# Graph attention and two graph convolutions in one kernel: x in quarters from two queues, the first adjacency chunk in column halves

## The chip, the cores and the metric

The kernel runs on one core of a Trainium2 chip. The metric is the device time of one execution in microseconds. The kernel before took 716.37 us (median of 3 runs, 716.34 to 716.73).

## The reference

Inputs: x (4096 x 128, f32), a 0/1 adjacency matrix adj (4096 x 4096, f32, about 0.1% ones and the diagonal), weights of an attention layer with four heads of 32 features, a second feature matrix x2 (4096 x 128), and the weights of two small three-layer networks.

```python
hp = (h @ W).reshape(n, H, FH)                      # h = x
s = jnp.einsum('nhf,hf->hn', hp, a_src)
d = jnp.einsum('nhf,hf->hn', hp, a_dst)
e = jax.nn.leaky_relu(s[:, :, None] + d[:, None, :], 0.2)
e = jnp.where(adj[None, :, :] > 0, e, -jnp.inf)
out = elu(einsum('hij,jhf->ihf', softmax(e, axis=2), hp))
x = layernorm(x + out)
# then, for (x, W1, b1) and (x2, W2, b2): ax = adj @ x; h = ax + (1 + eps) * ax;
# three times h = relu(h @ W[i].T + b[i]); both merged by Wm, bm
x = layernorm(x + merged)
```

## The kernel before

**Attention.** The 4096 rows are worked on in 8 chunks of 512 (four row tiles of 128, K = 4). The exponential of a leaky ReLU is one of two products of a row factor and a column factor, depending on whether s + d is positive. So for each chunk n and each step c (8 steps of 512 neighbours, in each step 16 pairs of a neighbour tile k and a head h) the kernel makes a 0/1 tile "s + d > 0" in fp8, ands it with the turned adjacency, and multiplies it on TensorE with operands (`parts`) that hold the exponentials and the projected features. ScalarE makes the first of the 16 comparisons of a step (`greater`, line 787), VectorE the rest (line 1178); how many is `ACT_STEPS` = 9, and in chunk 0 `ACT_FIRST[c]`. VectorE then ands the step's tile with the mask (`mask_group`, line 1160). The tiles lie in a ring of four; both makers wait on `b_used` until TensorE has used the place. TensorE multiplies per step 16 groups of four matmuls with the ring (line 638) and two with the bare mask (line 648); the latter also make adj @ x2, in chunk 0 only from step `X2_FROM` on, where the earlier steps' share is added (line 611). At a chunk's end ScalarE and VectorE copy the sums out of PSUM (`evacuate`, lines 845 and 1133); TensorE starts a tile of the next chunk when that tile is copied. ScalarE does so before step 2 of chunk 1 and before step 3 later. After the eighth chunk come the two networks, which the change does not touch.

**Adjacency.** POOL issues the loads, as they cast f32 to fp8: four transfers of 32 partitions for each row tile, into `mask`, which has eight tiles, the lower four for even chunks and the upper four for odd ones. VectorE turns each tile by 32x32 blocks into `maskT` (`turn`, line 1028), for the next chunk at the end of steps 4 to 7. SP stores each turned chunk to memory for the networks (`mask_words`).

**The opening.** SP loads W, `a`, then x in two halves of four transfers (line 365), then the networks' weights. TensorE turns x (`turn_x`, line 554; ScalarE copies even groups to `xT`, VectorE odd ones), multiplies it with W and the attention vectors (`project`, line 576), ScalarE copies the product (line 769) and VectorE takes d and s and a maximum from it (`projected`, lines 1002 to 1005). Order on TensorE: groups 0 to 3 turned, projections 0 and 1, groups 4 to 7 turned, projections 2 to 7, then the first chunk's scores (line 593), the weights turned (599), the score columns turned (603). ScalarE copies the first scores to `s_all` (783), makes two exponentials of d (801, 802), copies the weights (804), does two comparisons, then the first halves of operands 0 and 1 (`first_parts`, 794), then the other ten comparisons of step 0. VectorE finds the maximum of d; POOL reduces it over partitions (498); VectorE subtracts it (1036), scales the exponentials (1041, 1042) and makes the operands: `product(j)` (1049, 1051), and after ScalarE's part `second_parts(j)` (1059). The products 2 to 7, x2's maximum, scaling and splitting (1067 to 1081, 821) and the turns are put between the steps of chunk 0 by `open_stage` and `feed_first_chunk`.

`xT` lies in the upper four mask tiles, `x2raw` in the lower four, so that x2 is loaded when chunk 0 is turned, and chunk 1's adjacency when xT has been used.

Order of POOL's queue: identity, wait for x's first half, chunk 0 (16 transfers), all-reduce of the maximum, wait for the first scores and for x2, chunk 1 (16), all-reduce of x2's maximum, wait for `x2_second`, chunk 2.

```python
pool.wait_ge(x_landed[0], 16 * NB)
load_chunk(0)
pool.wait_ge(top_ready, 1)
pool.partition_all_reduce(topall[:], top[:], P, RMAX).then_inc(topall_ready, 1)
pool.wait_ge(s_first_sums, 1)
pool.wait_ge(x2_landed, 16 * NB)
load_chunk(1)
```

## Time and profile before

| | us |
|---|---|
| median of 3 runs | 716.37 |
| profiled execution | 716.45 |
| its span | 714.6 |
| TensorE busy | 669.9 (94%) |
| VectorE busy | 531.8 (74%) |
| ScalarE busy | 523.5 (73%) |
| POOL busy | 220.1 (31%) |

The span is the time from the first to the last instruction; every time below counts from its start. Busy time is not a bound by itself: the engines are needed unevenly, so stretches are read one by one. A row of a timeline gives start, length, engine, line, operation, and in brackets the idle time before it with what ended it. Neighbouring rows can overlap by a tenth of a microsecond, as the end of one instruction lies beyond the start of the next. PE is TensorE, ACT ScalarE, DVE VectorE.

### The profile page before, as it was taken

How to read it: one execution, taken by the hardware profiler on the slowest of the kernel's cores; microseconds unless marked ns; L12 is line 12 of the kernel's file. 1: busy time of each engine (PE TensorE's matmuls, PEld its weight loads, DVE VectorE, ACT ScalarE, POOL GpSimd, SP SyncE). 2: the span in 40 equal slices, each digit the busy share in tenths (PEclk: the TensorE clock that was granted, in tenths of full speed). 3: DMA queues.
4: the chain of work that ended last, by engine and by line, in shares of the span. 5: the costliest groups of instructions: out<-in, count | busy, mean ns of one | idle time of the engine just before them, and what ended most of it. 6: DMA issues, size and time to landing. Idle time of an engine off the chain costs nothing.

```text
span 714.6 us, 17165 instructions
## 1 busy us (share of the span) xinstructions
PE 669.9 (94%) x7127; PEld 552.0 (77%) x7127; DVE 531.8 (74%) x889; ACT 523.5 (73%) x744; POOL 220.1 (31%) x237
## 2 busy tenths in 40 slices
PE   4547999999999999999999999999999999999995
PEld 4447998998999999999999999999984444444443
DVE  2999989999998999899899899989877011111104
ACT  2799999999989989999998999999632232222232
POOL 4014523557547419408434141440511000000000
PEclk9968999999999999999999999999999999999999
DMA  8979999419609706903940110000015022444001
GB/s 177 100 154 210 106 194 145 46 49 195 70 2 230 80 4 194 108 12 122 144 47 18 44 17 1 2 10 23 2 48 218 16 69 108 147 148 142 6 16 30
DMA packets 47464, 61.70 MB, mean 86 GB/s; under 512 B 22944, under 2 KB 40992, under 8 KB 44960
## 3 DMA queue, kind: packets, MB, share of 16 engines
q0 software_dynamic: 18432, 16.79, 25.2%
q1 hardware_dynamic: 28768, 43.73, 19.9%
q8 instruction: 56, 0.92, 0.5%
q10 hardware_dynamic: 192, 0.13, 0.1%
q14 instruction: 16, 0.13, 0.1%
HBM read 94.11 MB, written 16.84 MB: 155 GB/s over the span
## 4 chain that ended last, share of the span: by engine, by line
PE 76%; ACT 20%; issue 1%; DVE 1%; DMA 1%; SPq 0%; DVEq 0%; ACTq 0%
PE ps L638 26%; PE ps L648 24%; ACT ring L787 17%; PE ps L683 16%; PE ps L665 5%; PE ps L673 2%; PE ps L576 1%; ACT parts L794 1%; DMA xs<-in_x_dram 1%; PE ps L554 1%; ACT parts L821 0%; PE ps L593 0%; PE ps L719 0%; PE ps L725 0%; ACT s_all L783 0%
## 5 line engine op out<-in xcount | busy, mean ns | idle before, releaser
L787 ACT ACTIVATE ring<-s_all,dbig 128x512 fp8e4<-128x512 f32 x589 | 431.2, 857 | 24.3 <-PE ps L638 24.3
L638 PE MATMUL ps<-parts,ring 128*128 128x132 f16 x4096 | 415.2, 223 | 24.8 <-DVE ring L1160 22.5
L648 PE MATMUL ps<-parts,maskT 128*128 128x260 f16 (+1 forms) x2048 | 387.2, 270 | 0.0
L638 PEld LDWEIGHTS ps<-parts,ring 128*128 128x128 fp8e4 x4096 | 323.9, 98 | 50.9 <-issue 25.7
L1178 DVE TENSOR_SCALAR ring<-s_all,dneg 128x512 uint8<-128x512 f32 x435 | 227.3, 619 | 14.3 <-PE ps L638 14.2
L648 PEld LDWEIGHTS ps<-parts,maskT 128*128 128x128 fp8e4 x2048 | 162.4, 98 | 0.0
L1160 DVE TENSOR_TENSOR ring<-ring,maskT 128x2048 int32<-128x2048 int32 x64 | 149.7, 2341 | 3.2 <-ACT ring L787 3.2
L492 POOL DMA_DIRECT2D mask<-in_adj_dram x128 | 79.7, 638 | 65.1 <-DMA mask<-in_L_gnn_x_dram 24.0
L1289 DVE TENSOR_TENSOR sums<-ps,xs 128x512 f32<-128x512 f32 x7 | 4.8, 692 | 119.5 <-PE ps L673 119.5
L683 PE MATMUL ps<-maskT,mask 128*128 128x512 fp8e4 x384 | 90.0, 387 | 0.0
L683 PEld LDWEIGHTS ps<-maskT,mask 128*128 128x128 f16 x384 | 36.8, 96 | 52.9 <-issue 8.0
L908 ACT ACTIVATE s_all<-ps,bias 128x512 f32<-128x512 f32 x36 | 24.7, 687 | 47.9 <-PE ps L665 47.9
L310 POOL TENSOR_TENSOR sums<-sums 128x264 f32<-128x264 f32 x29 | 23.7, 846 | 103.4 <-ACT sums L845 72.3
L333 POOL TENSOR_TENSOR sums<-sums,rden 128x512 f32<-128x512 f32 (+1 forms) x8 | 7.8, 969 | 134.8 <-DVE rden L1146 134.8
L665 PE MATMUL ps<-s_all,wt 128*128 128x512 f32 x84 | 39.6, 594 | 1.5 <-ACT s_all L920 1.5
L1028 DVE STREAM_TRANSPOSE maskT<-mask 128x1024 int32<-128x1024 int32 x32 | 39.4, 1231 | 0.1
L683 PE MATMUL ps<-ring,mask 128*128 128x512 fp8e4 x128 | 30.9, 387 | 0.0
L911 ACT ACTIVATE std<-moments,ln_eps 128x4 f32<-128x4 f32 x6 | 1.8, 297 | 36.5 <-DVE moments L1297 36.5
L665 PEld LDWEIGHTS ps<-s_all,wt 128*128 128x128 f32 x84 | 15.7, 188 | 15.7 <-issue 8.5
L683 PEld LDWEIGHTS ps<-ring,mask 128*128 128x128 f16 x128 | 12.3, 96 | 19.0 <-issue 5.1
L1133 DVE COPY sums<-ps 128x392 f32<-128x392 f32 x32 | 16.8, 563 | 10.2 <-PE ps L648 10.2
L532 POOL TENSOR_TENSOR xs<-xs,sums 128x512 f32<-128x512 f32 (+1 forms) x8 | 22.4, 2805 | 4.9 <-ACT sums L839 3.6
(133 smaller groups left out, 365.4 us busy)
## 6 DMA issues: line engine op xcount, KB each, us to landing
mask<-in_adj_dram POOLq DMA_DIRECT2D x128, 128.0 KB, 13.7
mask_words<-maskT SPq DMA_DIRECT2D x6, 2048.0 KB, 7.4
maskT<-mask_words SPq DMA_DIRECT2D x4, 2048.0 KB, 8.5
s_all<-s_rows SPq DMA_DIRECT2D x7, 1024.0 KB, 9.3
ring<-mask_words SPq DMA_DIRECT2D x2, 2048.0 KB, 10.6
xs<-in_x_dram SPq DMA_DIRECT2D x8, 256.0 KB, 6.8
mask<-in_L_gnn_x_dram SPq DMA_DIRECT2D x4, 512.0 KB, 7.9
x_sums<-x_turned_sums SPq DMA_DIRECT2D x128, 16.0 KB, 3.3
```

The lines of the kernel that those rows point to most:

```text
L310: last = eng.tensor_tensor(full[:, t, :, 0:4:2, :], full[:, t, :, 0:4:2, :], full[:, t, :, 1:4:2, :], ALU.add)
L492: pool.dma_start(mask[b * Q:(b + 1) * Q, n % 2 * K + t, :].rearrange("w (b j) -> w b j", b=NB), adj_v[n, t, b]).then_inc(adj_landed[n % 2 ...
L532: pool.tensor_tensor(rows_of(xs, n, tiles), rows_of(xs, n, tiles), neg[:, t0:t1], ALU.add).then_inc(combined, 1)
L638: mm = pe.matmul(ps[:, bank, at:at + HB], ringf8[:, c % RING, h, cols, k], head_parts[:, c * K + k, h], start=(c == 0 and k == 0 and (h == ...
L648: mm = pe.matmul(ps[:, 2 * t + 1, HB:HB + width], maskTf8[:, par, c, cols, k], z_x2_part[:, c * K + k, r, 0:width], start=False, stop=done ...
L665: pe.matmul(ps[:, 4 + q, :], wt[:, q * L + l, :], hid[:, 2 * q + l % 2, :], start=True, stop=True).then_inc(mlp_done, 1)
L683: mm = pe.matmul(ps[:, 2 * par, :], ypart[:, c, q, k, :], masks[:, c, :, k], start=(c == 0 and k == 0 and q == 0), stop=(c == NC - 1 and k ...
L787: return act.activation(ringf8[:, c % RING, h, :, k], s_all[:, par, h, :], ACT.Relu, bias=dbig[:, c * K + k, h:h + 1], scale=STEP_GAIN, sa ...
L908: act.activation(hid[:, 2 * q + (l + 1) % 2, :], ps[:, 4 + q, :], ACT.Relu, bias=bias[:, q * L + l:q * L + l + 1]).then_inc(hid_ready, 1)
L1028: dve.transpose(maskT[:, par, :, t * P:(t + 1) * P].rearrange("p c (b i) -> p b c i", b=NB), mask[:, par * K + t, :].bitcast(I32).rearrang ...
L1160: dve.tensor_tensor(ring[:, c % RING], ring[:, c % RING], maskT[:, par, c:c + 1, :].to_broadcast([P, H, CH]), ALU.bitwise_and).then_inc(b_ ...
L1178: last = dve.tensor_scalar(ring8[:, c % RING, h, :, k], s_all[:, par, h, :], dneg[:, c * K + k, h:h + 1], MASK_BYTE, ALU.is_gt, ALU.mult)
```

## The change

1. x is loaded in four quarters (two groups each). SP issues the blocks 0 and 2 of each, ScalarE's queue the blocks 1 and 3. SP's first quarter stands before W and `a`; the networks' weights wait for the last quarter. TensorE turns groups 0 and 1, 2 and 3, projects 0 and 1, turns 4 and 5, projects 2 and 3, turns 6 and 7, projects 4 to 7. Ahead of that it runs ten matmuls on the identity (`keep_warm`).
2. Chunk 0's adjacency is loaded in column halves: the columns of steps 0 to 3 after x's third quarter, the others after the all-reduce of d's maximum; VectorE turns the halves apart (`turn_first`), the second ones at steps 3 and 4.
3. `x2raw` lies in the upper mask tiles and is loaded when xT is no longer used. Chunks 0, 1, 3, 5, 7 use the lower mask tiles, chunks 2, 4, 6 the upper ones. Chunk 1's load stands behind the all-reduce of x2's maximum, and each of its tiles waits for the turn of chunk 0's tile.
4. On ScalarE the exponentials come before the copy of the first scores, and operands 0 and 1 before the comparisons of step 0. `ACT_FIRST` and `X2_FROM` have new values, and the small jobs of chunk 0 stand at other steps.
5. `w_src_all` lies in `third_part`.

```diff
-ACT_FIRST = (12, 10, 11, 11, 11, 11, 9, 10)
-X2_FROM = 4
+ACT_FIRST = (11, 12, 11, 11, 11, 11, 8, 10)
+X2_FROM = 3
+X_PARTS = 4
+WARM_OPENING = 10
...
-        x2raw = mask[:, 0:K, :].rearrange("p s j -> p (s j)").bitcast(F32).rearrange("p (t f) -> p t f", f=F)
+        x2raw = mask[:, K:2 * K, :].rearrange("p s j -> p (s j)").bitcast(F32).rearrange("p (t f) -> p t f", f=F)
...
+        def slots_of(par, n):
+
+            return 0 if (isinstance(n, int) and n == 0) or par == 1 else K
+
+        def load_x(eng, q, blocks):
+
+            for b in blocks:
+                eng.dma_start(xs[b * Q:(b + 1) * Q, q * NT // X_PARTS:(q + 1) * NT // X_PARTS, :].rearrange(
+                    "p (c k) f -> p c (k f)", k=K),
+                    x_v[b, :, q * NC // X_PARTS:(q + 1) * NC // X_PARTS]).then_inc(x_landed[q], 16)
...
+            load_x(sp, 0, (0, 2))
             sp.dma_start(wext[:, 0:F], w).then_inc(w_landed, 16)
             sp.dma_start(a_all, a.partition_broadcast(P)).then_inc(w_landed, 16)
...
+            for q in range(1, X_PARTS):
+                load_x(sp, q, (0, 2))
+            sp.wait_ge(x_landed[X_PARTS - 1], 16 * NB)
...
-            sp.wait_ge(turned, K)
+            sp.wait_ge(xw_sums, NC)
+            sp.wait_ge(s_first_sums, 1)
             for b in (0, 2, 1, 3):
                 sp.dma_start(x2raw[b * Q:(b + 1) * Q, :, :].rearrange("p (c k) f -> p c (k f)", k=K),
...
+            def load_first_half(half):
+
+                js = slice(half * JB // 2, (half + 1) * JB // 2)
+                for t in range(K):
+                    for b in (0, 2, 1, 3):
+                        pool.dma_start(mask[b * Q:(b + 1) * Q, t, :].rearrange("w (b j) -> w b j", b=NB)[:, :, js],
+                                       adj_v[0, t, b][:, :, js]).then_inc(
+                                           (adj_first if half == 0 else adj_landed)[t], 16)
+
             def load_chunk(n):
 
                 for t in range(K):
-                    if n >= 2:
+                    if n == 1:
+                        pool.wait_ge(turned, t + 1)
+                    if n > 2:
                         pool.wait_ge(turned, (n - 2) * K + t + 1)
...
-            pool.wait_ge(x_landed[0], 16 * NB)
-            load_chunk(0)
+            pool.wait_ge(x_landed[X_PARTS - 2], 16 * NB)
+            load_first_half(0)
             pool.wait_ge(top_ready, 1)
             pool.partition_all_reduce(topall[:], top[:], P, RMAX).then_inc(topall_ready, 1)
-            pool.wait_ge(s_first_sums, 1)
-            pool.wait_ge(x2_landed, 16 * NB)
-            load_chunk(1)
+            load_first_half(1)
             pool.wait_ge(x2_top, 1)
             pool.partition_all_reduce(x2top[:, 1:2], x2top[:, 0:1], P, RMAX).then_inc(x2_topall, 1)
+            load_chunk(1)
...
+            def keep_warm(count, bank):
+
+                for _ in range(count):
+                    pe.matmul(ps[:, bank, 0:P], ident[:], ident[:], start=True, stop=True)
+
             pe.wait_ge(ident_ready, 1)
+            keep_warm(WARM_OPENING, 7)
             pe.wait_ge(x_landed[0], 16 * NB)
-            turn_x(range(NC // 2))
+            turn_x(range(2))
+            pe.wait_ge(x_landed[1], 16 * NB)
+            turn_x(range(2, 4))
             pe.wait_ge(w_src_ready, 1)
             project(range(2))
-            pe.wait_ge(x_landed[1], 16 * NB)
-            turn_x(range(NC // 2, NC))
-            project(range(2, NC))
+            pe.wait_ge(x_landed[2], 16 * NB)
+            turn_x(range(4, 6))
+            project(range(2, 4))
+            pe.wait_ge(x_landed[3], 16 * NB)
+            turn_x(range(6, 8))
+            project(range(4, NC))
...
+            for q in range(X_PARTS):
+                load_x(act, q, (1, 3))
+
...
             projected(1)
             turned_x(4)
+            projected(2)
+            projected(3)
             turned_x(6)
-            for g in range(2, NC):
+            for g in range(4, NC):
                 projected(g)
-            act.wait_ge(s_first_sums, 1)
-            act.activation(s_all[:, 0, :, :], ps[:, 0:H, :], ACT.Copy).then_inc(s_first, 1)
...
                 act.activation(vz[:, 1], d_cols[:], ACT.Exp, scale=SLOPE).then_inc(vz_ready, 1)
+                act.wait_ge(s_first_sums, 1)
+                act.activation(s_all[:, 0, :, :], ps[:, 0:H, :], ACT.Copy).then_inc(s_first, 1)
+                for j in range(2):
+                    first_parts(j)
...
-                for k, h in steps[0:2]:
-                    greater(0, 0, 0, k, h)
-                for j in range(2):
-                    first_parts(j)
-                for k, h in steps[2:act_count(0, 0)]:
+                for k, h in steps[:act_count(0, 0)]:
...
             projected(1)
             turned_x(5)
+            projected(2)
+            projected(3)
             turned_x(7)
...
+            def turn_first(half, t):
+
+                dve.wait_ge((adj_first if half == 0 else adj_landed)[t], 16 * NB)
+                cs = slice(half * NC // 2, (half + 1) * NC // 2)
+                dve.transpose(
+                    maskT[:, 0, cs, t * P:(t + 1) * P].rearrange("p c (b i) -> p b c i", b=NB),
+                    mask[:, t, :].bitcast(I32).rearrange("p (b c w) -> p b c w", b=NB, w=Q)[:, :, cs]
+                ).then_inc(turned_first if half == 0 else turned, 1)
...
                 product(0)
                 product(1)
+                turn_first(0, 2)
+                turn_first(0, 3)
                 dve.wait_ge(s_turned, 1)
                 dve.tensor_copy(s_rows[:], ps[:, 6, 0:P]).then_inc(s_row_ready, 1)
-                turn(0, 0, 2)
                 second_parts(0)
                 second_parts(1)
-                turn(0, 0, 3)
...
+                if c == 1:
+                    second_parts(2)
+                    second_parts(3)
+                    x2_maximum()
                 if c == 2:
-                    second_parts(2)
-                    x2_maximum()
-                    product(5)
-                    second_parts(3)
-                if c == 3:
                     second_parts(4)
                     x2_scales()
+                    product(5)
+                if c == 3:
+                    turn_first(1, 0)
+                    turn_first(1, 1)
                     product(6)
                     x2_rest()
+                if c == 4:
+                    turn_first(1, 2)
+                    second_parts(5)
+                    turn_first(1, 3)
                     product(7)
```

## Rows read from the trace of the kernel before

**Rows 1.** The chain that ended last, by engine.
```profile
PE 76%; ACT 20%; issue 1%; DVE 1%; DMA 1%; SPq 0%; DVEq 0%; ACTq 0%
```
**Rows 2.** Windows: stretch, then busy us of each engine, clock, DMA share, GB/s.
```profile
core 0: us, PE busy (x) PEld busy (x) DVE busy (x) ACT busy (x) POOL busy (x), PEclk, DMA share, GB/s
86.00:146.00 60.00, 58.45 (x759) 54.89 (x757) 55.82 (x79) 60.00 (x87) 19.79 (x24) 1.00 0.85 121
146.00:206.00 60.00, 59.23 (x769) 55.62 (x767) 59.64 (x86) 58.15 (x83) 34.15 (x30) 1.00 0.56 94
```
**Rows 3.** Timeline of PE: start, length, what, idle time before it.
```profile
10.10 3.64 PE L554 MATMUL ps<-ident,xs 128*128 128x128 f32 x16 [10.10 <-DMA xs<-in_x_dram]
...
16.30 1.91 PE L554 MATMUL ps<-ident,xs 128*128 128x128 f32 x16
18.05 5.73 PE L576 MATMUL ps<-wext,mask 128*128 128x136 f32 x48
23.61 3.60 PE L593 MATMUL ps<-mask,sums 128*128 128x512 f32 x8
...
64.00 0.60 PE L638 MATMUL ps<-parts,ring 128*128 128x132 f16 x4 [5.02 <-DVE ring L1160]
...
116.62 0.40 PE L638 MATMUL ps<-parts,ring 128*128 128x132 f16 x4 [1.55 <-ACT sums L845]
```
**Rows 4.** Chain in order of time: start, length, what; last line: ACT's timeline.
```profile
27.24 1.88 ACT s_all L783
...
31.74 1.06 ACT parts L794
...
33.97 6.68 ACT ring L787 x10
...
116.14 0.39 ACT sums L845 x2
...
33.88 14.34 ACT L787 ACTIVATE ring<-s_all,dbig 128x512 fp8e4<-128x512 f32 x20
```
**Rows 5.** x's transfers, issue and time to landing; traffic of 5.6 to 9.3 us.
```profile
L365 SPq DMA_DIRECT2D xs<-in_x_dram x2: 432/432/432, 2.6 to 3.1; - x2
...
DMA to landing us min/median/max: 5.5/6.2/6.9
...
L365 SPq DMA_DIRECT2D xs<-in_x_dram x2: 529/543/557, 4.5 to 5.1; - x2
...
DMA to landing us min/median/max: 7.8/8.7/9.7
...
q1 hardware_dynamic: 516, 0.93, 103.8%
```
**Rows 6.** Adjacency issues and last landing; traffic of 16 to 34 and 40 to 48 us.
```profile
10.27 8.89 POOL L492 DMA_DIRECT2D mask<-in_adj_dram  x16 [8.54 <-DMA xs<-in_x_dram]
...
L492 POOL DMA_DIRECT2D mask<-in_adj_dram x5: 604/614/624, 16.4 to 18.5; - x5
DMA to landing us min/median/max: 14.6/15.7/17.4
...
q0 software_dynamic: 2058, 1.87, 111.4%
...
q1 hardware_dynamic: 958, 1.86, 107.3%
```
**Rows 7.** Timeline of DVE, opening and chunk 0.
```profile
24.68 0.68 DVE L1005 TENSOR_REDUCE top_xw<-maskT 128x1 f32<-128x512 f32 x1
...
26.22 1.25 DVE L1028 STREAM_TRANSPOSE maskT<-mask 128x1024 int32<-128x1024 int32 x1
27.39 0.25 DVE L1036 TENSOR_TENSOR d_cols<-d_cols,topall 128x128 f32<-128x128 f32 x1
...
31.57 1.22 DVE L1051 TENSOR_TENSOR sums<-maskT,sums 128x1024 f32<-128x1024 f32 x1
...
34.07 2.38 DVE L1059 TENSOR_TENSOR parts<-sums,parts 128x1056 f16<-128x1056 f32 x2
...
59.62 2.11 DVE L1178 TENSOR_SCALAR ring<-s_all,dneg 128x512 uint8<-128x512 f32 x5
```
**Rows 8.** Window in which the clock fell.
```profile
62.00:64.00 2.00, 0.00 (x1) 0.03 (x1) 2.00 (x2) 2.00 (x4) 0.00 (x0) 0.79 1.07 111
```

More of the change, by code:

```diff
@@ L166, in gat_gin_resnorm_kernel @@
         s_v = s_dram.rearrange("c h k i -> (c h k) i")
-        x_landed = [sem(f"x_landed{half}") for half in range(2)]
+        x_landed = [sem(f"x_landed{q}") for q in range(X_PARTS)]
         w_landed = sem("w_landed")
@@ L172, in gat_gin_resnorm_kernel @@
         x2_landed = sem("x2_landed")
+        adj_first = [sem(f"adj_first{t}") for t in range(K)]
         adj_landed = [sem(f"adj_landed{r}") for r in range(2 * K)]
@@ L1012, in _ @@
             turned_x(5)
+            projected(2)
+            projected(3)
             turned_x(7)
-            for g in range(2, NC):
+            for g in range(4, NC):
                 projected(g)
@@ L1025, in turn @@
             def turn(n, par, t):
[L1027 removed]
+                slot = slots_of(par, n) + t
+                dve.wait_ge(adj_landed[slot], n * (8 * NB) + (24 * NB if par == 1 else 0))
                 dve.transpose(
                     maskT[:, par, :, t * P:(t + 1) * P].rearrange("p c (b i) -> p b c i", b=NB),
[L1030 removed]
+                    mask[:, slot, :].bitcast(I32).rearrange("p (b c w) -> p b c w", b=NB, w=Q)
                 ).then_inc(turned, 1)
[L1033 removed]
+            def turn_first(half, t):
[5 more added lines that the diff above has]
+                ).then_inc(turned_first if half == 0 else turned, 1)
+            turn_first(0, 0)
             dve.wait_ge(topall_ready, 1)
@@ L1038, in _ @@
             link(dve.reciprocal(hscale[:], topall[:, H:H + 1]))
-            turn(0, 0, 1)
+            turn_first(0, 1)
             dve.wait_ge(vz_ready, 2)
@@ L1173, in compare @@
                         dve.wait_ge(*s_there(n, par))
-                        dve.wait_ge(turned, n * K + K)
+                        if first:
+                            dve.wait_ge(turned_first, K)
+                        else:
+                            dve.wait_ge(turned, n * K + K)
+                    if first and c == NC // 2 + 1:
+                        dve.wait_ge(turned, K)
                     if first and c == 1:
```

28 lines of the change are left out of this document (10 added, 18 removed).

## The prediction

> **What bounds the kernel now.** I read the shares of the chain that ended last first, because they say which engine set the end. TensorE holds 76% of it and ScalarE 20% [rows 1]: ScalarE's share lies at the beginning and TensorE's after it. The windows say where the hand-over is. From 86 to 146 us ScalarE is busy 60.00 of 60.00 us and TensorE 58.45; from 146 to 206 us TensorE is busy 59.23 and ScalarE 58.15 [rows 2]. After that TensorE has no gap until the attention ends. So an edit in the opening is worth what it moves the stream of ScalarE, up to the second attention chunk, as long as TensorE is not late by itself.
>
> The timeline of TensorE shows its three holes before that: 10.10 us until x has landed, 5.02 us before 64.00 and 1.55 us before 116.62 [rows 3]. The last one is the decisive one. Chunk 0's sums were complete at 116.62 - 1.55 = 115.07 us, but ScalarE copied them out only at 116.14, after its comparisons for two steps of chunk 1 [rows 3, 4]. ScalarE works without a pause from 27.24, the copy of the first scores, to that evacuation [rows 4]. Its work in between (85 comparisons of chunk 0, 18 of chunk 1, eight operand copies, x2's part, the weights) is the same in number before and after: the new list, 11+12+11+11+11+11+8+10, is 85, as the old one. What has to be found is therefore when the stream starts and whether it gets new holes.
>
> The profiled execution took 716.45 us, its span is 714.6 us, so 1.85 us lie around it; it stands 0.08 us above the median of the three runs, 716.37.
>
> **x by quarters from two queues.** Before, the fourth x transfer (the first half complete) was issued at 3.1 us and took 6.9 us: 9.97. The eighth was issued at 5.05 and took 9.7: 14.75 [rows 5]. While x streams, 0.93 MB move in 3.7 us [rows 5], that is 250 GB/s, and the engines' share is full (103.8%). The second queue therefore does not raise that rate; it brings the first bytes of x forward, since x now goes ahead of W and a. Each quarter is 0.52 MB, 2.1 us at 250 GB/s. I start the flow at about 2.5 us, because ScalarE's own issues come behind its table load, and add the lag of one to two us seen before between bytes moved and the fourth transfer's landing. That gives quarter 0 at 6.6 us, quarter 1 (with W and a, 0.19 MB) at 8.8, range 7.5 to 10, then 10.9 and 13.0. The early end is the flow without ScalarE's delay, the late end x at the old 9.97.
>
> The Trainium skill, page "DMA: Bandwidth & Descriptors", section "Issuing engines are not separate DMA queues", says that starting transfers from several engines saves sequencer time only, as all use the same 16 engines. The full share in rows 5 agrees. By that rule, without my earlier start of the flow, quarter 1 would be at about 10 and the forecast 1.2 us later.
>
> **TensorE's opening.** At full clock one group of four transposes costs 1.91 / 4 = 0.48 us and one group of projections 5.56 / 6 = 0.93 (5.73 is the row with the last one's tail); the first 16 transposes took 3.64, as the clock was low [rows 3]. The ten matmuls of keep_warm run before x is there, as soon as the identity is made, and cost nothing; whether they raise the clock I bound by the same row: nothing, if the clock is low through quarter 1, costs 2 to 3 groups' doubling, 1.8 us; I take it as raised. From 8.8: groups 2 and 3 to 9.75, projections 0 and 1 to 11.6, groups 4 and 5 to 12.55, projections 2 and 3 to 14.4, groups 6 and 7 to 15.35. Here the new order has a hole. projection 4 needs all turned copies, and VectorE now has projected(2) and projected(3) in front of turned_x(7). VectorE needs 0.93 us for each (0.68 of it the reduction in rows 7, the rest two short copies): they end at 15.05 and 15.97, turned_x(7) at 16.65. TensorE loses 1.3 us. Then projections 4 to 7 to 20.35, and the first scores (3.45 us, rows 3) at 23.8. Before they were at 27.22, so 3.4 earlier.
>
> VectorE's last projected() ends at 20.35 + 0.6 + 0.95 = 21.9, before at 24.68 + 0.68 = 25.36 [rows 7]. Then the small operations on d (about 0.7), the all-reduce on POOL, and the subtraction that gives exp_ready. From the last projection to that subtraction's end there were 27.60 - 25.36 = 2.3 us, with a whole turn of 1.25 in it [rows 7]. The new turn is half as large, 0.65 us as an estimate by its elements, so between 1.6 and 2.3 us remain; I take 1.95, as how much of the all-reduce the turn hid is not seen. exp_ready comes at 23.85. The all-reduce must not wait for POOL: POOL's sixteen issues take 8.89 us [rows 6] and now start at quarter 2, 10.9, and end at 19.8, before top_ready at 22.6. If x were 3 us later it would wait.
>
> **ScalarE's stream.** The exponentials now stand ahead of the score copy: 23.85 to 24.35, copy 1.88 to 26.2. VectorE: exp_ready 23.85, two short operations and the second half turn to about 25.1, the two scalings 0.65, product 0 1.3 to 27.05, product 1 to 28.3 [1.22 each in rows 7, plus the column copy]. So ScalarE waits 0.85 for product 0 and 0.2 for product 1, copies it to 29.4 (1.06, rows 4) and the weights to 30.35. Before, ScalarE had filled that wait with the weights and two comparisons: its second operand copy ended at 33.97 with ten of twelve comparisons to go [rows 4]. One comparison costs 14.34 / 20 = 0.717 [rows 4]. For equal work the stream is at 30.35 + 12 x 0.717 against 33.97 + 10 x 0.717, so 3.62 - 1.43 = 2.2 us earlier. From the early start of 3.4 us, 1.2 are given back to these waits.
>
> With the rest of the stream unchanged in amount, the evacuation at 116.14 comes at 113.9, TensorE enters chunk 1 2.2 us earlier, and all after it keeps this distance: **716.45 - 2.2 = 714.25, on the median's scale 714.2 us**. The order of first_parts and x2's copy among the steps changes nothing in the sum. X2_FROM = 3 moves 32 of the short x2 matmuls into a wider step and costs TensorE about as much as it saves.
>
> **Adjacency by column halves: what can be late.** POOL issues 16 transfers with half the data, then after the all-reduce 16 more (8.89 us more of POOL, to about 33, behind which only x2's all-reduce waits, which is wanted at about 51). The DVE turns are halved, so eight cost what four did. The question is when the first half has landed. Before, the last tile landed at 18.5 + 17.4 = 35.9 us; the traffic runs at 1.87 MB in 18 us, 104 GB/s written, so a transfer of 128 KB occupies the engines for 1.25 us, and sixteen 20 us [rows 6]. Half transfers cost between 0.63 us (by bytes) and 1.25 us (by the piece). x's and x2's packets are 2 KB, like the new ones' reads: 958 packets in 8 us [rows 6], 0.134 us each per engine, which would make a half transfer (8 packets per engine) 1.07 us; but those write 2 KB too. I take 0.7, nearest to bytes, as the writes here are 512 B. First work from about 12, the rest of x 1.0 us, the weights' 0.5 MB (issued once x is in; 2.1 at x's rate, more for their 512 B rows) 2.7, then 16 x 0.7 = 11: the first half lands at 27. VectorE wants its last tile at 28.95. Until ScalarE would notice there is more: after the turns come the score rows 0.2, two second parts 2.4, five comparisons 2.1, three products 3.7 [rows 7], which ends at 37.9, and ScalarE wants the last product at 30.35 + 11 x 0.717 + 2 = 40.2. So 2.3 us of slack: landing by 31.2 costs nothing, each us after it costs one.
>
> x2 (2.1 MB, 9 us at the 233 GB/s of rows 6) is now issued at about 24 and shares the engines with the second halves (11 us). It is wanted at about 44 and lands at 24 + 2 + 9 + 9 = 44 by equal shares; up to 2 us of lateness fall into VectorE's reserve. The second halves are wanted at about 62. Chunk 1's adjacency now goes where chunk 0's lay, and each tile waits for turned: tiles 0 and 1 from 62, tiles 2 and 3 from about 72 and 74. Chunk 0's mask store (2 MB) joins at 74 instead of 50. Tile 0 has its landing 7 to 9 us after its issue and is wanted at 76; tile 3 lands by 62 + 1.5 + 20 + 6 = 89.5 and is wanted at 97. Behind these waits on POOL stands only the load of chunk 2, wanted beyond 140. Cost 0; without the 7 us of reserve each us would stop VectorE, and through the masks TensorE.
>
> **TensorE's clock at the boundary.** The mask that ended the 5.02 us hole at 64.00 follows ScalarE's third step: 30.35 + 34 x 0.717 + 2.9 = 57.7, plus 2.3 for the mask, about 60.2, nearly 4 us earlier. TensorE is packed from there and would finish chunk 0 1.7 us further ahead of ScalarE than before: the hole of 1.55 becomes about 3.3 us. In the hole before 64.00 the clock fell at 63.2 (0.79 as the mean of 62 to 64), 4.2 us after the last matmul; after 1.55 us of idling it stayed at full [rows 3, 8]. 3.3 lies between; I take it as staying.
>
> **Rivals.**
> - *The halves cost by the piece* (slower side). Place: adj_first[3] ahead of turn_first(0, 3). For it: nothing in the page shows a 2 KB read at the pace of bytes, and the x2 row says 1.07. Against: those rows write four times as much. At 1.25 us each the first half lands at 15.7 + 20 = 35.7; less 31.2 that is 4.5 us: 718.7. At 1.07 it lands at 32.8: 715.8. It decides from 0.97 us per transfer on. The skill's page "DMA: Bandwidth & Descriptors", section "Rules for kernel authors", wants small transfers coalesced and calls those under 64 KB mostly overhead. A half writes just 64 KB; that rule speaks for this rival.
> - *Half of the gain goes to TensorE's clock or x*. The clock stays low in the opening (+1.8), or x's first half is not earlier (+1.2), or the 3.3 us hole drops the clock and TensorE runs half of chunk 1's first step at low pace (a step is 7.4 us at full clock; about +2.7, less its 60 - 59.23 = 0.77 us of idling in 146 to 206 [rows 2], so +2). Each gives 715.4 to 716.4.
> - *More gain*: quarter 1 at 7.5 and an all-reduce that was hidden by the old turn: 1.3 + 0.35 earlier, 712.6.
> - *The quarters do nothing at all*, since ScalarE's stream starts where the projections let it: then 716.4. The rows speak against it, as TensorE's first 27 us are packed from x's landing on.
>
> **How the numbers follow.** Forecast (713.2 to 715.4) 0.46, more gain 0.13, half or all of the gain lost (715.4 to 717.0) 0.24, halves by the piece 0.17 (a third of it ends within 0.2% of before). What a measurement here can tell from no change is 0.2%, 1.4 us: under 714.9 is faster, over 717.8 slower. Faster: 0.13 and most of the forecast, 0.55. Slower 0.15, the rest 0.30. The range goes from 712.5 to 718.0: up to the lower part of the slower rival and down to the larger gain.
>
> **What would show it.** First transposes at about 6.6 us and matmuls of 0.48 us per group; a hole of 1.3 us before projection 4; the score copy at 24.4 instead of 27.24; no idle time of VectorE before turn_first(0, 2) or (0, 3), where the rival has 4 to 7 us; ScalarE's first evacuation at about 113.9, with TensorE's hole before it at 3.3 us and its clock at 1.00. The forecast is wrong if ScalarE's stream shows a hole of over 1 us between 30 and 114 us, or if TensorE has no hole at the end of chunk 0.

## The result, and the profile after

The changed kernel takes **719.99 us** (median of 5 runs, 719.39 to 720.79). The kernel before took 716.34 us beside it (5 runs, 715.54 to 716.73), so the ratio is 1.0056 with a 95% interval of 1.0045 to 1.0067. The forecast was 714.2 us and the range ended at 718.0: the change is slower by 3.6 us, not faster by 2.2, and the prediction was wrong in sign and outside its range. The profiled execution took 720.53 us with a span of 718.7, 4.1 us more than the 714.6 of before.

The chain that ended last still belongs to TensorE and ScalarE, but "issue", time in which an engine waited for nothing that the profile shows, has doubled its share of [rows 1]:

```profile
PE 82%; ACT 12%; DVE 2%; issue 2%; DMA 1%; SPq 0%; DVEq 0%; POOL 0%; ACTq 0%
3.06 6.89 DMA xs<-in_x_dram
...
24.38 4.72 issue
```

(After: the chain's shares, then two of its pieces in order of time: start, length, what.) The first piece is the second quarter of x, the other a gap of 4.72 us right after VectorE's `top` was ready. POOL's timeline says whose gap it is:

```profile
12.49 8.91 POOL L506 DMA_DIRECT2D mask<-in_adj_dram  x16 [10.76 <-DMA xs<-in_x_dram]
29.10 0.39 POOL L525 PARTITION_ALL_REDUCE topall<-top  x1 [7.70 <-issue]
29.38 8.84 POOL L506 DMA_DIRECT2D mask<-in_adj_dram  x16
54.55 1.95 POOL L528 PARTITION_ALL_REDUCE x2top<-x2top  x1 [16.33 <-DVE x2top L1120]
...
L525 POOLq MODIFY_POOL_CONFIG  x2: 119/119/119, 21.3 to 21.4; - x2
```

(After: POOL's timeline, then the row of the all-reduce's line for its sequencer: count, ns, first and last start.) POOL's sixteen issues end at 21.40. As they end, its sequencer executes two instructions called MODIFY_POOL_CONFIG, and the all-reduce starts only at 29.10, 7.70 us after the last issue, although `top` was there at 24.37. The second all-reduce, at 54.55, has no such pair ahead of it and starts as soon as its input is there.

VectorE and ScalarE wait for that result:

```profile
8.97 0.29 DVE L1022 TENSOR_TENSOR sums<-wext,sums 128x128 f32<-128x128 f32 x1 [8.97 <-DMA sums<-in_L_gnn_a_dram]
...
23.99 0.38 DVE L1064 TENSOR_REDUCE top<-d_cols 128x4 f32<-128x128 f32 x1
...
29.53 0.29 DVE L1089 TENSOR_TENSOR d_cols<-d_cols,topall 128x128 f32<-128x128 f32 x1 [4.28 <-POOL topall L525]
...
33.87 1.29 DVE L1081 STREAM_TRANSPOSE maskT<-mask 128x512 int32<-128x512 int32 x2
...
29.86 0.31 ACT L841 ACTIVATE sums<-d_cols 128x128 f32<-128x128 f32 x1 [7.14 <-DVE d_cols L1089]
...
30.27 1.86 ACT L844 ACTIVATE s_all<-ps 128x2048 f32<-128x2048 f32 x1
32.83 2.30 ACT L834 ACTIVATE parts<-sums 128x1056 f16<-128x1056 f32 x2 [0.70 <-DVE sums L1102]
35.04 1.01 ACT L848 ACTIVATE wt<-ps 128x1024 f32<-128x1024 f32 x1
...
119.45 1.65 ACT L886 ACTIVATE sums<-ps 128x396 f32<-128x396 f32 x4
```

(After: the timelines of DVE and ACT.) `top` is complete at 23.99 + 0.38 = 24.37. ScalarE's stream begins at 29.86 instead of the 23.85 of the prediction, and the evacuation of chunk 0's sums comes at 119.45 against 116.14 in [rows 4]. The turn at 33.87 has no bracket: VectorE never waited for the adjacency's first half in this execution.

TensorE's timeline after, with the windows of the chunk boundary (busy us of each engine, granted clock, DMA share, GB/s):

```profile
1.78 3.95 PE L610 MATMUL ps<-ident 128*128 128x128 f32 x20 [1.78 <-POOL ident L498]
5.58 1.04 PE L580 MATMUL ps<-ident,xs 128*128 128x128 f32 x8
9.99 1.09 PE L580 MATMUL ps<-ident,xs 128*128 128x128 f32 x8 [3.38 <-DMA xs<-in_x_dram]
10.96 2.12 PE L602 MATMUL ps<-wext,mask 128*128 128x136 f32 x16
...
18.13 3.94 PE L602 MATMUL ps<-wext,mask 128*128 128x136 f32 x32 [1.46 <-DVE mask L1035]
...
120.09 0.40 PE L675 MATMUL ps<-parts,ring 128*128 128x132 f16 x4 [3.09 <-ACT sums L886]
...
118.00:120.00 2.00, 0.00 (x0) 0.00 (x0) 1.97 (x5) 2.00 (x5) 0.00 (x0) 1.00 1.11 103
120.00:121.00 1.00, 0.91 (x12) 0.90 (x13) 1.00 (x4) 1.00 (x4) 0.00 (x0) 0.96 1.11 103
121.00:122.00 1.00, 1.00 (x9) 0.80 (x8) 1.00 (x4) 1.00 (x3) 0.00 (x0) 0.50 1.12 104
122.00:124.00 2.00, 2.00 (x16) 1.73 (x15) 2.00 (x2) 2.00 (x4) 0.00 (x0) 0.50 1.16 108
124.00:126.00 2.00, 2.00 (x27) 1.86 (x25) 2.00 (x7) 2.00 (x5) 0.00 (x0) 0.92 1.22 112
```

**Where the 4.1 us are.** TensorE enters chunk 1 at 120.09 instead of 116.62 [rows 3]: 3.47 us. The other 0.6 come behind it. At 120.9, though the matmuls had resumed 0.8 us before, the clock fell to 0.50, which is the lower of its two levels (1.2 GHz), and stayed there for about 3.4 us by the windows (0.1 before 121, 3.0 to 124, 0.3 behind it); I put its cost at 1.7 us, half of that. As TensorE was then later against the others, a hole of 0.77 us that the kernel before has ahead of chunk 2 (at 176.81) is gone, which gives part of it back. (An f32 matmul that is not a transpose shows as two in these rows: the x20 of the first are the ten of `keep_warm`.)

### The profile page after: what moved, and what is told of

The parts are those of the page before. It is cut to its first block, busy times and chain, and to the rows that moved or that the text cites. A ratio compares the mean times of both kernels' runs of the same rounds, so it can differ in the third digit from the quotient of the medians.

```text
span 718.7 us, 17168 instructions
## 1 busy us (share of the span) xinstructions
PE 672.3 (94%) x7115; PEld 552.3 (77%) x7115; DVE 531.2 (74%) x893; ACT 523.8 (73%) x744; POOL 225.1 (31%) x253
## 4 chain that ended last, share of the span: by engine, by line
PE 82%; ACT 12%; DVE 2%; issue 2%; DMA 1%; SPq 0%; DVEq 0%; POOL 0%; ACTq 0%
PE ps L675 30%; PE ps L685 28%; PE ps L720 16%; ACT ring L827 10%; PE ps L702 5%; PE ps L710 2%; DMA xs<-in_x_dram 1%; ACT parts L834 1%; PE ps L602 1%; DVE top_xw L1046 0%; PE ps L756 0%; PE ps L762 0%; DVE sums L1104 0%; PE ps L580 0%; PE ps L767 0%
## 5 line engine op out<-in xcount | busy, mean ns | idle before, releaser
L1240 DVE TENSOR_SCALAR ring<-s_all,dneg 128x512 uint8<-128x512 f32 x435 | 224.3, 608 | 15.5 <-PE ps L675 15.5
L1217 DVE TENSOR_TENSOR ring<-ring,maskT 128x2048 int32<-128x2048 int32 x64 | 151.4, 2368 | 4.3 <-ACT ring L827 4.3
L519 POOL DMA_DIRECT2D mask<-in_adj_dram x112 | 68.7, 631 | 32.6 <-DVE maskT L1081 17.2
L1072 DVE STREAM_TRANSPOSE maskT<-mask 128x1024 int32<-128x1024 int32 x28 | 34.3, 1224 | 0.0
L702 PEld LDWEIGHTS ps<-s_all,wt 128*128 128x128 f32 x84 | 15.6, 188 | 15.7 <-issue 8.5
```

What stands on the lines that cost most here:

```text
L519: pool.dma_start(mask[b * Q:(b + 1) * Q, slot, :].rearrange("w (b j) -> w b j", b=NB), adj_v[n, t, b]).then_inc(adj_landed[slot], 16)
L702: pe.matmul(ps[:, 4 + q, :], wt[:, q * L + l, :], hid[:, 2 * q + l % 2, :], start=True, stop=True).then_inc(mlp_done, 1)
L1072: dve.transpose(maskT[:, par, :, t * P:(t + 1) * P].rearrange("p c (b i) -> p b c i", b=NB), mask[:, slot, :].bitcast(I32).rearrange("p (b ...
L1217: dve.tensor_tensor(ring[:, c % RING], ring[:, c % RING], maskT[:, par, c:c + 1, :].to_broadcast([P, H, CH]), ALU.bitwise_and).then_inc(b_ ...
L1240: last = dve.tensor_scalar(ring8[:, c % RING, h, :, k], s_all[:, par, h, :], dneg[:, c * K + k, h:h + 1], MASK_BYTE, ALU.is_gt, ALU.mult)
```

## The experiments

**Theory.** The first all-reduce needs a load of POOL's code that starts only when the issues queued ahead of it are done and takes some 7 us. In the kernel before it lies inside the wait for `top` (POOL's last issue ended at 19.16, the all-reduce came at 26.19). The change moves POOL's issues 2.2 us later and `top` 1.7 us earlier, so the load is uncovered. (The runs show the gap, its place and what removes it; that it is a load of code is taken up where the prediction is answered.) **Rival 1:** the order of ScalarE's opening (exponentials before the score copy) costs the time. **Rival 2:** TensorE's clock. **Rival 3:** x from two queues lands late.

### The load, taken out and put in

`e1_after_early_reduce` is the kernel after with an all-reduce of zeros that nobody reads, directly behind the identity:

```diff
+            pool.memset(early[:], 0.0).then_inc(early_zero, 1)
+            pool.wait_ge(early_zero, 1)
+            pool.partition_all_reduce(early[:, 1:2], early[:, 0:1], P, RMAX)
```

> The kernel after, with one all-reduce of a zeroed column put on POOL right after the identity, ahead of all adjacency loads; nothing reads it. Theory A (POOL needs about 7.7 us between its last issue ahead of the first all-reduce and that all-reduce, once, because the code of the all-reduce has to be loaded; in the kernel before 7.0 us of it lay under the wait for the maximum): the load now lies in the wait for x, the all-reduce of the maximum starts within 0.2 us of top_ready (24.4), ScalarE's exponentials at about 26.0 instead of 29.86, its first evacuation at about 116 instead of 119.6, and the time is 716.0 to 716.6. Rival B (the all-reduce was held up by the traffic of the adjacency halves or of x2): it still starts at about 29 and the time stays at 720. Rival C (the column halves are what costs): ScalarE starts earlier, but VectorE then waits before turn_first(0, 3), and the time stays over 718.

Measured: 718.20 us, ratio 1.0026 (1.0012 to 1.0039), ten runs from 714.91 to 719.59.

```profile
9.33 0.38 POOL L504 PARTITION_ALL_REDUCE early<-early  x1 [7.54 <-issue]
12.31 8.90 POOL L511 DMA_DIRECT2D mask<-in_adj_dram  x16 [2.60 <-DMA xs<-in_x_dram]
25.83 0.39 POOL L530 PARTITION_ALL_REDUCE topall<-top  x1 [4.62 <-DVE top L1069]
...
10.75 3.68 PE L607 MATMUL ps<-wext,mask 128*128 128x136 f32 x16
...
117.05 0.60 PE L680 MATMUL ps<-parts,ring 128*128 128x132 f16 x4 [3.08 <-ACT sums L891]
...
11.00:14.00 3.00, 3.00 (x15) 3.00 (x14) 1.28 (x5) 0.71 (x2) 1.68 (x3) 0.50 0.23 60
```

(The same kernel: POOL's timeline, TensorE's, and a window.) The gap has moved to the idle all-reduce, under the wait for x, and the real one is released by `top`. That is the mechanism. The median fell by 1.8 us and missed the expected 716.0 to 716.6; the profiled execution fell by 3.2 (span 715.5 against 718.7). Another cost came up: in this execution the clock stood at 0.50 from 11 to 14 us, projections 0 and 1 took 3.68 us instead of 2.12, and `top` came at 25.73 instead of 24.37.

`e2_before_early_reduce` is the same edit in the kernel before.

> The kernel before with the same idle all-reduce right after the identity. Theory A: no change within 0.3%, as the load of the code lay under the wait for top_ready; the first adjacency issue may come up to 1.5 us later, which VectorE's third turn may see (0 to +1 us). Rival B: no change either; this run is the control for e1, it shows that the extra instruction itself gains or costs nothing (716 to 717.5).

Measured: 716.31, ratio 1.0004 (0.9994 to 1.0014). Where the load is covered, taking it away is worth nothing.

`e3_before_pool_late` lets the kernel before pay for it: POOL waits for all of x.

```diff
-            pool.wait_ge(x_landed[0], 16 * NB)
+            pool.wait_ge(x_landed[1], 16 * NB)
```

> The kernel before with one edit: POOL starts chunk 0's adjacency when the second half of x is in (14.75 us) instead of the first (10.27), so 4.5 us later. Theory A: the issues end at 23.6, the all-reduce starts 7.0 to 7.7 us later, at about 31, against 26.19, and the whole stream of ScalarE moves with it: +3 to +4.5 us, 719.5 to 721. Rival B (traffic): the all-reduce starts at once at about 26.2, and only the late landing of the adjacency costs (last turn 36.4 moves to about 40), 717 to 719.

Measured: 722.32, ratio 1.0078 (1.0061 to 1.0095). POOL's timeline of it:

```profile
14.67 8.92 POOL L492 DMA_DIRECT2D mask<-in_adj_dram  x16 [12.94 <-DMA xs<-in_x_dram]
33.04 0.39 POOL L498 PARTITION_ALL_REDUCE topall<-top  x1 [9.45 <-issue]
```

One wait of the old kernel, moved, costs it 6 us, more than the whole change. It came out above what was expected because the load took 9.45 us here, not 7. The edit also makes the adjacency land later, but VectorE never waits for it in this profile, so that rival does not hold.

`e4_after_pool_early` is the kernel after with POOL started one quarter earlier (`x_landed[X_PARTS - 2]` becomes `x_landed[1]`).

> The kernel after, with POOL's first adjacency issue after x's second quarter (9.97) instead of the third (12.49). Theory A: issues, all-reduce and ScalarE's start come 2.5 us earlier, 717.5 to 718.0, less up to 0.5 for the longer flight of x's last quarter. Rival B: the earlier traffic delays the rest and gives nothing, 720.

Measured: 718.79, ratio 1.0029 (1.0018 to 1.0041), 1.2 us below the kernel after. The all-reduce is released by `top` (7.93 us after POOL's last issue), but at 27.25: here too projections 0 and 1 were slow, 3.83 us at a clock of 0.50, and `top` came 2.7 us later than in the kernel after. So the gain was again smaller than expected (717.5 to 718.0), for the most part by the clock.

### The clock

`e5_after_warm_between` adds to e1 seven matmuls on the identity between the transposes of quarter 0 and the wait for quarter 1.

```diff
             turn_x(range(2))
+            keep_warm(7, 7)
```

> e1 (the kernel after with the early idle all-reduce) and seven more matmuls on the identity after groups 0 and 1 are turned. In the profiles of e1 and e4 the granted clock fell to half during the wait for x's second quarter, and projections 0 and 1 took 3.7 us, in the kernel after it stayed and they took 2.1. Theory A (that fall, which comes in some executions and not in others, is the rest of the loss and the spread of e1): the clock is 1.00 from 6 to 20 us, the projections take 2.0, the spread falls below 2 us and the median is 715.8 to 716.6. Rival D (TensorE's pace there is not on the path, as VectorE's reductions pace the projections): the median stays at 718.

`e6_after_warm_boundary` adds to e5 forty matmuls into unused PSUM columns, in the hole ahead of chunk 1.

```diff
                 attend(n, n % 2)
+                if n == 0:
+                    pe.wait_ge(dve_evac, 1)
+                    for _ in range(40):
+                        pe.matmul(ps[:, 1, ACC - BANK0:ACC - BANK0 + 120], ...)
```

> e5 and, between chunk 0 and chunk 1, 40 matmuls of 120 columns into unused columns of PSUM on TensorE, which wait for VectorE's first evacuation copy only. Theory A: TensorE's hole of 3.1 us before chunk 1 is filled, the clock no longer falls to half about 4 us after chunk 0's last matmul, the first step of chunk 1 is done 1.6 to 1.8 us earlier, of which TensorE's hole before chunk 2 takes 0.8 back: 0.6 to 1.0 us below e5. Rival: TensorE at half clock still has reserve to ScalarE there, and nothing changes.

Measured: e5 716.38, ratio 1.0007 (0.9998 to 1.0017); e6 715.53, ratio 0.9999 (0.9988 to 1.0010). In both profiles the opening is at full clock and projections 0 and 1 take 2.02 us. So the clock in the opening had cost 1.8 us in e1 (718.20 to 716.38). The 0.85 us from e5 to e6 is not clear of the noise: the two intervals overlap, as do the runs (714.71 to 718.24 against 715.17 to 718.59). The spread of e5, 3.5 us, did not fall below 2 as expected. The one profile of e5 is of its fastest execution and shows full clock after a hole as long as in the kernel after:

```profile
114.86 0.40 PE L681 MATMUL ps<-parts,ring 128*128 128x132 f16 x4 [3.12 <-ACT sums L892]
...
114.00:116.00 2.00, 1.14 (x16) 1.11 (x17) 2.00 (x6) 2.00 (x6) 0.00 (x0) 1.00 1.13 106
```

In the profiles of after, e1 and e4 the clock fell at such a hole (3.08 or 3.09 us), in that of e9 at one of 2.24 us. A hole of that length lets the clock fall in some executions and not in others, which could also account for the wide spread of e1 and e5; that was not traced in the single executions.

`e7_before_warm` and `e8_before_warm_early` ask what the same two steps give the kernel before: twenty matmuls on the identity ahead of the wait for x, and then the idle all-reduce as well.

> The kernel before with 20 matmuls on the identity ahead of the wait for x. TensorE turns groups 0 to 3 in 1.9 us instead of 3.6, so that the first scores and the maximum of d are ready 1.7 to 2.5 us earlier (top_ready at about 23.8). Theory A (the first all-reduce can't start until about 7 us after POOL's last issue, 19.2): it starts at 26.2 as before, ScalarE's stream is bound by exp_ready now, and the time stays within 0.5 us of 716.2. Rival B (there is no such delay on POOL): the all-reduce starts at 24 and the time is 714.0 to 714.6.

> e7 and the early idle all-reduce of e2. Theory A: now the all-reduce of the maximum starts at about 24, and ScalarE's stream, which starts with the copy of the first scores, 1.7 to 2.3 us earlier: 714.0 to 714.8, under both kernels. Rival B: as e7, 714 in both.

Measured: e7 715.37, ratio 0.9990 (0.9980 to 0.9999); e8 715.24, ratio 0.9990 (0.9981 to 1.0000). The second step gave 0.13, which is nothing within the noise, where I had expected 1.4 to 2.2; and e7 came out a little faster than the 716.2, within 0.5, that was expected of it. ACT's timelines of e7 and e8 explain both:

```profile
26.41 1.88 ACT L785 ACTIVATE s_all<-ps 128x2048 f32<-128x2048 f32 x1 [2.84 <-PE ps L595]
25.05 1.88 ACT L790 ACTIVATE s_all<-ps 128x2048 f32<-128x2048 f32 x1 [2.84 <-PE ps L600]
```

In e8 the all-reduce came at 23.97 instead of 25.98, but ScalarE's score copy runs ahead of its exponentials, in e8 from 25.05 to 26.9: in the old order the copy covers the all-reduce, and what it starts with is TensorE's scores. In these two profiles they differ because x landed 0.9 us earlier in that execution of e8 (TensorE's first transpose at 9.75 against 10.63), not because of the edit.

### ScalarE's order

That miss led to `e9_after_act_order`: the kernel after, with the exponentials behind the score copy again and the weights and two comparisons ahead of the operand copies.

```diff
+                act.wait_ge(s_first_sums, 1)
+                act.activation(s_all[:, 0, :, :], ps[:, 0:H, :], ACT.Copy).then_inc(s_first, 1)
                 act.wait_ge(exp_ready, 1)
...
-                act.wait_ge(s_first_sums, 1)
-                act.activation(s_all[:, 0, :, :], ps[:, 0:H, :], ACT.Copy).then_inc(s_first, 1)
-                for j in range(2):
-                    first_parts(j)
...
+                for k, h in steps[0:2]:
+                    greater(0, 0, 0, k, h)
+                for j in range(2):
+                    first_parts(j)
-                for k, h in steps[:act_count(0, 0)]:
+                for k, h in steps[2:act_count(0, 0)]:
```

> The kernel after with one edit: ScalarE's order is that of the kernel before (score copy, exponentials, weights, two comparisons, operands 0 and 1, ten comparisons of the first twelve less one). Theory A' (the old order covered the wait for the all-reduce and for the products with the score copy, the weights and two comparisons; the new order stands before exp_ready with all of it undone): score copy from 25.4 to 27.3, exponentials at 29.9, weights and two comparisons inside the wait for product 0, the second operand copy still ends at about 35.1 but with nine instead of eleven comparisons to go and the weights done: 2.3 to 2.5 us earlier, 717.5 to 718.0. Rival (VectorE's masks bound the stream, not ScalarE's own order): 719.5 to 720.

Measured: 717.86, ratio 1.0023 (1.0013 to 1.0032), 2.1 below the kernel after. ACT's timeline of it:

```profile
26.76 1.88 ACT L841 ACTIVATE s_all<-ps 128x2048 f32<-128x2048 f32 x1 [2.84 <-PE ps L630]
30.13 0.31 ACT L843 ACTIVATE sums<-d_cols 128x128 f32<-128x128 f32 x1 [1.49 <-DVE d_cols L1091]
...
30.54 1.00 ACT L846 ACTIVATE wt<-ps 128x1024 f32<-128x1024 f32 x1
31.45 1.56 ACT L827 ACTIVATE ring<-s_all,dbig 128x512 fp8e4<-128x512 f32 x2
```

The all-reduce is as late as in the kernel after (29.38, gap 8.16), the exponentials start at 30.13 instead of 29.86, and still the evacuation comes at 117.53 instead of 119.45: 1.88 us of copy lie inside the wait, and the weights and two comparisons fill the wait for product 0. This execution also lost some time to the clock in the opening (projections 0 and 1 took 2.83 us), so that the order's gain is rather larger. So rival 1 holds a real part, 2.1 of the 3.6 us by the medians: the new order made ScalarE pay for the late load in full. The two causes overlap, as the old order hides what the load delays.

### x's queues and the projections' order

`e10_one_queue` is e6 with all of x's transfers issued by SP, quarter by quarter.

```diff
-            load_x(sp, 0, (0, 2))
+            load_x(sp, 0, (0, 2, 1, 3))
...
-                load_x(sp, q, (0, 2))
+                load_x(sp, q, (0, 2, 1, 3))
...
-            for q in range(X_PARTS):
-                load_x(act, q, (1, 3))
```

> e6, with all sixteen x transfers issued by SP, quarter by quarter, and none by ScalarE. Theory E (two queues share the engines, so the later quarters of ScalarE's queue run ahead of SP's first ones and quarter 1 is complete only when most of x is): quarter 1 lands at 8.2 to 9.0 instead of 9.2 to 10.0, a at about 7 instead of 8.5, quarter 3 as before; the stream starts 1 us earlier, 714.3 to 714.9. Rival (the last quarter, not quarter 1, sets the pace): no change, 715.5.

Measured: 714.46, ratio 0.9968 (0.9956 to 0.9981), 1.1 below e6. The queues of the kernel after in 0 to 10 us (packets, MB, share), then, of e10, the transfers issued in 4 to 6 us:

```profile
q1 hardware_dynamic: 736, 0.95, 43.1%
q10 hardware_dynamic: 569, 0.94, 37.6%
```
```profile
L366 SPq DMA_DIRECT2D xs<-in_x_dram x5: 427/427/428, 4.0 to 5.9; - x5
...
DMA to landing us min/median/max: 3.0/3.4/3.5
```

With two queues, ScalarE's (q10) had moved 0.94 of its 1.05 MB by 10 us, parts of quarters 2 and 3 among them, when SP's share of quarter 1 had only just come in. With one queue each transfer lands at most 3.5 us after its issue (up to 8.2 with two), `a` at 6.48 instead of 8.97, quarter 1 at about 9, and its six runs spread over 0.9 us only, all below the fastest of e6. Rival 3 holds too, for about 1 us. Two queues are not late every time: in the profile of e5, quarter 1 was in by 9.25 as well. By the Trainium skill, page "DMA: Bandwidth & Descriptors", section "Issuing engines are not separate DMA queues", transfers from several engines interleave on the same 16 engines. The two rows agree, as both queues moved data in the same stretch; the price here is that pieces wanted in order arrive mixed.

`e11_projected_order` is e6 with both remaining turns of x put back ahead of projected(2) (VectorE's part; on ScalarE turned_x(6) moves in the same way):

```diff
             turned_x(5)
-            projected(2)
-            projected(3)
             turned_x(7)
-            for g in range(4, NC):
+            for g in range(2, NC):
```

> e6, with turned_x(6) and turned_x(7) back ahead of projected(2) on ScalarE and VectorE. If TensorE's hole of 1.46 us before projection 4 is worth something, it shrinks to about 0.7, and the last reduction of VectorE ends 0.7 to 0.8 us earlier: 714.7 to 715.0. If VectorE's eight reductions pace the end of the phase in either order: no change, 715.5.

Measured: 714.97, ratio 0.9982 (0.9972 to 0.9991), 0.56 below e6, a difference about as large as the noise of the two; the hole ahead of projection 4 is 0.88 us instead of 1.46. VectorE's timeline of this run shows a wait that the kernel after does not have:

```profile
30.53 0.71 DVE L1088 STREAM_TRANSPOSE maskT<-mask 128x512 int32<-128x512 int32 x1 [0.54 <-DMA mask<-in_adj_dram]
```

It is the last turn of the adjacency's first half.

### Together

`e12_all_three` is e6 with the edits of e9, e10 and e11.

> e6 with the one queue of e10, the order of e11 and ScalarE's old order as in e9. If all three gains are real and add up: 0.9 from x, 0.7 from the reductions, 0.7 from ScalarE's waits, 713.0 to 713.6, which would be the fastest of all. If the early reduction on POOL ends only at 9 to 11 us and POOL's issues end after top_ready, the gains are capped at about 1 us: 714.5.

Measured: **713.07**, ratio 0.9955 (0.9938 to 0.9972; 712.67 to 714.07). This kernel beats both: 3.2 us below the one before, 6.9 below the one after. Its timelines of POOL, ACT and PE:

```profile
7.62 0.42 POOL L504 PARTITION_ALL_REDUCE early<-early  x1 [5.84 <-issue]
...
22.61 0.39 POOL L530 PARTITION_ALL_REDUCE topall<-top  x1 [2.91 <-DVE top L1070]
...
23.70 1.88 ACT L847 ACTIVATE s_all<-ps 128x2048 f32<-128x2048 f32 x1 [2.84 <-PE ps L636]
25.47 0.30 ACT L849 ACTIVATE sums<-d_cols 128x128 f32<-128x128 f32 x1
...
113.22 0.40 PE L681 MATMUL ps<-parts,ring 128*128 128x132 f16 x4 [0.57 <-ACT sums L894]
```

Nothing waits for the all-reduce, the score copy starts on TensorE's scores and runs straight into the exponentials, and chunk 1 starts at 113.22, 3.4 us before [rows 3]; the span, 711.2, is 3.4 us shorter as well. The whole distance is kept, as the prediction's last step said it would be; in the kernel after the distance had grown from 3.47 to 4.1 us by the clock.

## Why the prediction was wrong, step by step

**The step that failed** is "The all-reduce must not wait for POOL", with the numbers behind it: the issues end at 19.8, before `top_ready` at 22.6. The comparison of the two times was nearly right (21.40 against 24.37 measured), but it took POOL as ready when its issues are done. The profile of before held the warning, in a row that I passed over: MODIFY_POOL_CONFIG twice at 19.1, on the all-reduce's own line.

```profile
26.19 0.40 POOL L498 PARTITION_ALL_REDUCE topall<-top  x1 [7.03 <-DVE top L1021]
...
L498 POOLq MODIFY_POOL_CONFIG  x2: 119/119/119, 19.1 to 19.1; - x2
```

(Before: POOL's timeline, and the row of line 498 for its sequencer.) I read the 7.0 us idle before the all-reduce as a wait for `top`, since `top` was named as its releaser, and did not ask whether POOL could have run it sooner. The slack of 2.8 us that I saw (22.6 - 19.8) was a deficit of 4.7 (29.10 - 24.37). The Trainium skill, page "GPSIMD Engine Reference", section "2.1 Instruction dispatch", says that the first call to freshly loaded code pays about 6 us that no instruction shows. Rows of this case agree in kind and measure 5.8 to 9.5 us. That the gap of this case is that load of code is argued from it; the runs show that the gap comes once, ahead of the first all-reduce, and moves with it.

**Exponentials at 29.86 instead of 23.85**, 6.0 us late. Where nothing is in the way they follow `top` by 1.08 us (e1: 25.73 and 26.81), so they would have come at 25.45. Of the 6.0 us, 4.4 are then this load and 1.6 the earlier steps (`top` at 24.37 instead of 22.6, of which the shorter way from `top` to the exponentials gives 0.2 back).

**x by quarters.** Quarter 0, predicted at 6.6, was in by 5.58 at the latest, as keep_warm ended there and the transposes followed without a wait: ScalarE's issues began at 0.7, not behind its table load as I had assumed. Quarter 1 was predicted at 8.8 and landed at 9.95, the old time of x's first half to 0.02 us [rows 5]. My working had the Trainium skill's rule on issuing engines in it, as a forecast 1.2 us later; the rule gave the right time in this execution. What it meant was that the bytes of later quarters share the engines; e10 shows that one queue brings quarter 1 to about 9.

**TensorE's opening.** The rates held: from start to start 0.44 us per group against 0.48 and 0.93 per projection against 0.93, a hole of 1.46 against 1.3. "I take it as raised" held for the clock in the profile of after, but not in e1, e4 and e9, where a wait of 1.9 to 3.2 us for quarter 1 lay ahead of the projections; e5 took 1.8 us back. The length of the wait alone does not decide, as in the profile of after it was 3.38 us.

**ScalarE's stream.** From the exponentials to the evacuation I had 113.9 - 23.85 = 90.05 us; measured are 119.45 - 29.86 = 89.6. The wait for product 0 was 0.70 against 0.85. The step was right in size, but its place in the sum was not tested: the 1.2 us "given back to these waits" could be had without a loss (e9, 2.1 with the late load). What the old order is worth with the load covered no run measures alone: e12 is 1.4 below e10, with the projections' order (0.56 in e11) in it. I had described the new order and not asked what the old one covered.

**Adjacency by halves.** Cost 0 was right for the kernel after, but the landing was mis-sized: its last first-half transfer was issued at 20.8 and landed at about 30.3, not 27. From my own start of 15.7 that is about 0.9 us for each half transfer, an estimate, instead of 0.7, and close to the 0.97 from which the rival "the halves cost by the piece" would decide. It cost nothing as VectorE, itself late by the load, asked for the last tile at about 34.5; in e11, where it was on time, it waited 0.54 us. So the slowdown came from elsewhere, but that no wait shows in the kernel after is partly owed to the load. Waits of VectorE for x2, the second halves and chunk 1's tiles did not show up.

**The boundary.** The hole was predicted at 3.3 us and is 3.09, although everything is 3.5 us later, but the way there was another, so the agreement is partly luck. I had TensorE packed from 60.2 with six steps to go. In the kernel after it waited ahead of the second step and not the third, resumed at 58.78 with seven to go, and lost another 1.7 us in four short waits. (My list of the holes of before also leaves out one of 17.47 us ahead of 45.66; it lies under ScalarE's unbroken stream and costs nothing.) "I take it as staying" failed for the clock: it fell after the hole. That case stood among the rivals, with +2 us; the net was 0.6 in the span. The medians of e5 and e6 differ by 0.85, within their noise.

**The sum again**, with measured terms: 714.2 + 4.4 for the load + 1.6 for x and the projections - 0.4 for the stream + 0.6 for the clock = 720.4; the median is 720.0. Without the load the change would by this sum have been at about 716, inside the range and no measurable gain; e5, where neither the load nor the clock holds up the opening, has 716.38.

**What stays open.** Why the load takes 5.84 us in one execution and 9.45 in another. Its shortest values were found where it began early and x came from one queue (e10 6.07, e12 5.84). With the same early start and two queues it took 7.54 in e1, 7.81 in e6, 8.85 in e11 and 9.32 in e5. e10 differs from e6 by the queue alone, but each value is one execution, and e5 and e6, which are alike up to there, differ by 1.5 us. And whether the clock's fall at the boundary explains the spread of single runs.

## What to carry to other kernels

When an engine's idle time is charged to a producer, check whether the engine itself was ready: here a load of code of 7 us hid behind such a wait, and the edit that moved both ends of the wait paid for 4.7 of it. An idle call of the same kind at the kernel's start, under the first loads, removes it for 0.4 us of an engine that has nothing to do, if it is over when the engine's first real work is due (in e5 it ended at 11.49, and POOL's first issue came right behind it). Order work ahead of a late input so that what doesn't need it comes first (the score copy before the exponentials), and issue pieces that are wanted in order from one queue.

## What the runs showed of the hardware

- The first all-reduce on POOL starts 5.8 to 9.5 us after the last work ahead of it, behind two MODIFY_POOL_CONFIG (0.12 us each in the kernels before and after, 1 to 3 ns where the idle call stands first); later ones show no such gap. The pair comes only when the sixteen DMA issues before it in the program are done (21.3 in the kernel after, 19.1 before, 23.5 in e3). The pair alone is no sign of a gap: another, of 6 and 11 ns, stands at 1.3 us ahead of the identity's select, which starts at 1.45.
- The clock fell to 0.50 at 120.9 us in the kernel after, 3.9 us after TensorE's last work before the hole, although it was working again since 120.09; in e5 it stayed at 1.00 through a hole of the same length. With forty narrow matmuls in the hole (e6) it stood at 1.00.
- With x split over two queues, single 128 KB transfers took up to 8.2 us to land; from one queue, up to 3.5 in e10 and 3.9 in e12.
